# Moving the second batch's step sizes into the first scan period, splitting the first norm, and forming two of three chunk states from high and low parts

**Trace summary.** How to read it: one execution, slowest core, us unless ns; L and a number is a source line. 1 busy time by engine, 2 the same in 40 slices (tenths; PEclk the granted TensorE clock), 3 DMA queues, 4 the chain that set the end, 5 groups by cost and what they waited for, 6 DMA issues and landing times.

```text
span 1900.8 us, 27978 instructions
## 1 busy us (share of the span) xinstructions
PE 1813.6 (95%) x9906; PEld 1468.1 (77%) x9906; DVE 1374.2 (72%) x2142; ACT 1298.7 (68%) x2525; POOL 787.9 (41%) x611
## 2 busy tenths in 40 slices
PE   6788999999999999999999999999999998899997
PEld 5566888887887888787878787888888876677786
DVE  4578878787778778887788787868787868535323
ACT  4677868686768676867788687867777775334342
POOL 2132534343434343444444343444343424355453
PEclk9899999999999999999999999999999999899999
DMA  3335433343335332534252325232534253133342
GB/s 121 147 97 167 129 114 96 120 139 106 120 113 157 106 120 100 169 101 126 101 166 87 123 83 168 83 134 93 176 93 133 92 167 100 40 88 101 113 131 67
DMA packets 134105, 222.68 MB, mean 117 GB/s; under 512 B 11600, under 2 KB 65616, under 8 KB 125520
## 3 DMA queue, kind: packets, MB, share of 16 engines
q1 hardware_dynamic: 133968, 220.91, 36.6%
HBM read 215.62 MB, written 5.24 MB: 116 GB/s over the span
## 4 chain that ended last, share of the span: by engine, by line
PE 79%; ACT 11%; DVE 4%; issue 3%; POOL 2%; DMA 1%; SPq 0%; DVEq 0%; ACTq 0%; POOLq 0%
PE bank L1274 21%; PE bank L1276 20%; PE bank L1275 20%; PE bank L1331 5%; ACT pm L661 4%; PE bank L1341 4%; PE bank L1313 3%; PE bank L1323 3%; ACT sg L691 1%; POOL yT_l L497 1%; ACT sw_h L592 1%; ACT L647 1%; DMA raw<-w_stream 1%; PE bank L1299 1%; ACT x_ch L642 1%
## 5 line engine op out<-in xcount | busy, mean ns | idle before, releaser
L460 POOL TENSOR_TENSOR sw_l<-raw,sw_h 128x512 fp32r<-128x512 f32 x334 | 434.1, 1305 | 808.2 <-ACT sw_h L592 808.0
L1274 PE MATMUL bank<-xT_h,sw_h 128*128 128x512 f32 x1336 | 547.6, 410 | 7.4 <-DVE x_ch L959 3.9
L1276 PE MATMUL bank<-xT_l,sw_h 128*128 128x512 f32 x1336 | 524.9, 393 | 0.0
L1275 PE MATMUL bank<-xT_h,sw_l 128*128 128x512 f32 x1336 | 523.6, 392 | 0.0
L871 DVE SCALAR_TENSOR_TENSOR x_ch<-bank,cpar,x_ch 128x511 f32<-128x511 f32 (+2 forms) x384 | 287.1, 748 | 114.9 <-ACT x_ch L642 105.9
L661 ACT ACTIVATE pm<-pm,gs 128x128 f32<-128x128 f32 x1024 | 320.1, 393 | 0.0
L1274 PEld LDWEIGHTS bank<-xT_h,sw_h 128*128 128x128 f32 x1336 | 253.5, 190 | 70.2 <-issue 16.6
L1275 PEld LDWEIGHTS bank<-xT_h,sw_l 128*128 128x128 f32 x1336 | 253.7, 190 | 56.8 <-issue 7.5
L1276 PEld LDWEIGHTS bank<-xT_l,sw_h 128*128 128x128 f32 x1336 | 252.8, 189 | 55.1
L1274 PE MATMUL bank<-wo_h,yT_h 128*128 128x512 f32 x600 | 242.0, 403 | 16.7 <-POOL yT_l L497 12.9
L642 ACT ACTIVATE x_ch<-bank,cpar 128x512 f32<-128x512 f32 x128 | 99.1, 774 | 207.0 <-PE bank L1276 206.9
(11 more groups left out here) (111 smaller groups left out, 2532.2 us busy)
## 6 DMA issues: line engine op xcount, KB each, us to landing
raw<-w_stream SPq DMA_DIRECT2D x352, 256.0 KB, 4.7
pm<-css SPq DMA_DIRECT2D x64, 1024.0 KB, 4.8
ebc<-ecs SPq DMA_DIRECT2D x96, 256.0 KB, 4.7
raw<-f_stream SPq DMA_DIRECT2D x91, 256.0 KB, 2.8
acc<-x_in SPq DMA_DIRECT2D x8, 256.0 KB, 5.0
gsd<-acc SPq DMA_DIRECT2D x2, 1024.0 KB, 4.9
gs<-gsd SPq DMA_DIRECT2D x16, 128.0 KB, 4.7
x_ch<-x_in SPq DMA_DIRECT2D x8, 256.0 KB, 5.8
```

The source lines that it names most:

```text
L460: pool.tensor_tensor(sw_l[:, d, :], src, sw_h[:, d, :].bitcast(fp32), ALU.subtract).then_inc(s_lo, 1)
L1274: pe.matmul(to, lh, rh, start=first, stop=False)
L1275: pe.matmul(to, ll, rh, start=False, stop=False)
L1276: return pe.matmul(to, lh, rl, start=False, stop=last)
```

**Old kernel.**

| what | value |
|---|---|
| time, median of 3 runs | 1900.92 us (1900.38 to 1908.06) |
| profiled execution: its time / its span | 1902.64 us / 1900.8 us |
| PE busy | 1813.6 us (95%) |
| PE weight load busy | 1468.1 us (77%) |
| DVE / ACT / POOL busy | 1374.2 / 1298.7 / 787.9 us |
| chain that ended last | PE 79%, ACT 11%, DVE 4%, issue 3%, POOL 2%, DMA 1% |

**Task.**

```python
dt = jnp.clip(jax.nn.softplus(dt + dt_bias), DT_MIN, DT_MAX)     # step sizes, [B, S, 128 heads]
dA = jnp.swapaxes(dtc, 2, 3) * A[None, None, :, None]            # per chunk of 128 tokens
cs = jnp.cumsum(dA, axis=-1)
...
xdt = xc * dtc[..., None]
Ydiag = jnp.einsum('bchls,bcshp->bclhp', scores, xdt)
decay_states = jnp.exp(cs[..., -1:] - cs)
states = jnp.einsum('bclhn,bchl,bclhp->bchpn', Bc, decay_states, xdt)
...
out = (yg_g * rstd).reshape(Bsz, S, INTER) * norm_w
return out @ out_proj_w.T
...
x = x + _layernorm(_L0_attn_ref(_layernorm(x, axis=-1), ...), axis=-1)
```

**Modification.**

1. The states of chunks 0 and 1 become three-part products. ACT rounds the first two chunks of the turned B and all of `xdec` to high parts (`keep_b`, `decayed_high`), DVE and GpSimd subtract for the low parts (`low_b`, `decayed_low`), in the buffers `yT_h` and `yT_l`. `states` comes one slice later, and so does the chunk behind it. Chunk 2 keeps the plain product.
2. The second batch's step sizes are made in period 1, steps (1, 0) to (1, 2), beside the scan of unit 0, and are stored at (1, 3). The banks come out of the rotation of the projections.
3. Each quarter of the first input has a semaphore of its own; ACT normalises quarters 2 and 3 while DVE does 0 and 1, and TensorE turns each quarter when it is ready.

The diff, cut to its core:

```diff
...
         c_ch = sb("c_ch", [P, 2, SEQ])
-        b_tok = sb("b_tok", [P, SEQ])
+        b_tok_h = sb("b_tok_h", [P, 2 * CHUNK], f32r)
+        b_tok_l = sb("b_tok_l", [P, 2 * CHUNK], f32r)
+        b_tok = sb("b_tok", [P, CHUNK])
         pm = sb("pm", [P, 2, GH, CHUNK])
...
                         order += [("T", 0, kt) for kt in range(KT)]
-                    order += [s for s in step_slices(t, c) if s[0] != "out"]
+                    slices = [s for s in step_slices(t, c) if s[0] != "out"]
+                    if (t, c) == (1, 0):
+                        slices.insert(0, ("dtp", 1, 0))
+                    if (t, c) == (1, 1):
+                        slices += [("sum", 1, n) for n in range(3)]
+                    if (t, c) == (1, 2):
+                        slices.insert(1, ("turn", 1, 0))
+                    order += slices
                     if c >= 2 and w is not None:
...
+        def step_bank(kind, b, n):
+            if b:
+                return xp_bank((kind, b, n))
+            return {"dtp": bank[4], "sum": bank[5 + n], "turn": bank[3]}[kind]
...
                     load_until(RING[min(RING.index(before[-1]) + SW, len(RING) - 1)])
-                if (t, c) == (1, 0):
+                if (t, c) == (1, 3):
                     store_sets(1)
...
+            def decayed_low(u, c):
+                pool.wait_ge(s_xhi, n_xhi[u, c])
+                pool.tensor_tensor(parts_of(yT_l), xdec[:], parts_of(yT_h).bitcast(fp32), ALU.subtract).then_inc(s_xlo, 1)
...
                         advance(ahead_of(s))
+                        if n == 0 and v is not None:
+                            decayed(v, c)
                         if n == 1 and v is not None:
-                            decayed(v, c)
+                            decayed_low(v, c)
                 else:
...
                     act.wait_ge(s_smm, n_smm[u - 1, NC - 2, 1])
-                act.copy(b_tok[:], m_bank(("btr", u))[:]).then_inc(s_btk, 1)
+                act.copy(b_tok_h[:], m_bank(("btr", u))[:, 0:2 * CHUNK])
+                act.copy(b_tok[:], m_bank(("btr", u))[:, tok(2)]).then_inc(s_btk, 1)
+            def decayed_high(u, c):
+                act.wait_ge(s_xdec, n_xdec[u, c])
+                if c == 0 and u >= 2:
+                    act.wait_ge(s_oh, n_oh[u - 2, NC - 1, 1])
+                if c:
+                    act.wait_ge(s_smm, n_smm[u, 0, 1])
+                act.copy(parts_of(yT_h), xdec[:]).then_inc(s_xhi, 1)
             def y_high(w, c, h):
                 n = n_yhi[w, c, h] - 1
                 act.wait_ge(s_yg, n_yg[w, 4 * h + 3])
                 if n >= YB:
                     act.wait_ge(s_oh, n + 1 - YB)
+                if w + 1 < NU and c == 0:
+                    act.wait_ge(s_smm, n_smm[w + 1, 1, 1])
                 act.copy(yT_h[:, n % YB, :, :], x_ch[:, w % 3, 4 * h:4 * h + 4, tok(c)]).then_inc(s_yhi, 1)
...
                         conv_silu(u, waiting.pop(0))
+                    if n == 1 and v is not None and in_parts(c):
+                        decayed_high(v, c)
                     if n == 4 and follows is not None:
                         decays(*follows)
+                    second_sizes(t, c, n)
                 if not ring:
...
+            def keep_exps(b):
+                for n, r in ((1, R_DEC), (2, R_CD)):
+                    act.wait_ge(s_csm, 3 * b + n + 1)
+                    act.activation(rows(b, r), per_chunk(step_bank("sum", b, n)[:]), ACT.Exp).then_inc(s_dexp, 1)
+                act.wait_ge(s_dtc, N_DTC * b + 6)
+                act.activation(scratch(b, 3), step_bank("sum", b, 0)[:], ACT.Exp).then_inc(s_dexp, 1)
             def keep_sums(b):
-                act.wait_ge(s_dtc, N_DTC * b + 6)
-                act.activation(scratch(b, 3), bank[5][:], ACT.Exp).then_inc(s_dexp, 1)
-                for n, r in ((2, R_DEC), (3, R_CD)):
-                    act.wait_ge(s_csm, 3 * b + n)
-                    act.activation(rows(b, r), per_chunk(bank[4 + n][:]), ACT.Exp).then_inc(s_dexp, 1)
                 act.wait_ge(s_ncm, b + 1)
-                act.copy(rows(b, R_CS), per_chunk(bank[3][:])).then_inc(s_dexp, 1)
+                act.copy(rows(b, R_CS), per_chunk(step_bank("turn", b, 0)[:])).then_inc(s_dexp, 1)
+            def second_sizes(t, c, n):
+                if (t, c, n) == (1, 0, 1):
+                    softplus(1)
+                if (t, c, n) == (1, 1, 0):
+                    keep_dt(1)
+                if (t, c, n) == (1, 1, 3):
+                    keep_exps(1)
+                if (t, c, n) == (1, 2, 1):
+                    keep_sums(1)
...
             advance(RING[0])
+            act.wait_ge(s_less, 1)
+            for j in (2, 3):
+                act.activation(scratch(0, j), acc[:, 0, j, :], ACT.Identity, bias=less[:, j:j + 1], scale=lnr[:, 1, j:j + 1]).then_inc(s_xna, 1)
             for kt in range(KT):
...
             tap_first(0)
+            keep_exps(0)
             keep_sums(0)
...
             tap_first(4)
-            softplus(1)
-            keep_dt(1)
             clamped(0, 0, 0)
             tap_first(5)
             clamped(0, 0, 1)
             tap_first(6)
             clamped(0, 0, 2)
-            keep_sums(1)
             clamped(0, 0, 3)
...
+            def low_b(u):
+                dve.wait_ge(s_btk, u + 1)
+                if u:
+                    dve.wait_ge(s_smm, n_smm[u - 1, 1, 1])
+                dve.tensor_tensor(b_tok_l[:], m_bank(("btr", u))[:, 0:2 * CHUNK], b_tok_h[:].bitcast(fp32), ALU.subtract).then_inc(s_btl, 1)
...
                         seen += 1
+                        if seen == 1 and v is not None and c == 0:
+                            low_b(v)
                         if seen == 2 and v is not None:
                             y_half(v, c, 0)
                         if seen == min(4, len(ring)) and v is not None:
                             y_half(v, c, 1)
+                        if seen == min(5, len(ring)) and v is not None:
                             state(v, c)
-                        if seen == min(5, len(ring)) and v is not None:
+                        if seen == min(6, len(ring)) and v is not None:
                             with_dt(v, c + 1)
...
                 dve.wait_ge(s_csm, 3 * b + 1)
-                dve.tensor_copy(scratch(b, 2), bank[5][:]).then_inc(s_dtc, 1)
+                dve.tensor_copy(scratch(b, 2), step_bank("sum", b, 0)[:]).then_inc(s_dtc, 1)
             T_BANKS = [3, 5, 6, 7]
+            def input_part(j):
+                dve.wait_ge(s_xin0[j], 16)
+                return acc[:, 0, j, :]
+            def first_norm():
+                dve.wait_ge(s_lnr, 1)
+                dve.scalar_tensor_tensor(less[:], mv[:, :, 0], -1.0, lnr[:, 1, :], op0=ALU.mult, op1=ALU.mult).then_inc(s_less, 1)
+                for j, done in ((0, s_xn0), (1, s_xn)):
+                    dve.tensor_scalar(scratch(0, j), acc[:, 0, j, :], mv[:, j, 0:1], lnr[:, 1, j:j + 1], ALU.subtract, ALU.mult).then_inc(done, 1)
             def input_stats(b):
-                dve.wait_ge(s_xin[b], 16 * NC)
+                dve.wait_ge(s_xin1, 16 * NC)
                 stats(("in", b), lambda j: acc[:, b, j, :])
             def input_norm(b):
                 normalise(("in", b), lambda j: scratch(b, j), lambda j: acc[:, b, j, :])
-            input_stats(0)
-            input_norm(0)
+            stats(("in", 0), input_part)
+            first_norm()
             for kt in range(KT):
...
                 token_low(("in", 1), kt, bank[T_BANKS[kt]])
-            taps(0, 2)
-            step_sizes(1)
-            taps(0, 3)
-            taps(0, 4)
-            step_clip(1)
-            taps(0, 5)
-            keep_cumulative(1)
-            taps(0, 6)
-            taps(0, 7)
+            for k in range(2, CT):
+                taps(0, k)
+            second_sizes = {(0, 0): step_sizes, (1, 0): step_clip, (1, 2): keep_cumulative}
             for t in range(1, LAST):
                 for c in range(NC):
-                    step(t, c)
+                    step(t, c, lambda n: second_sizes[c, n](1) if t == 1 and (c, n) in second_sizes else None)
...
                 elif kind == "btr":
-                    pe.wait_ge(s_btk, key[0] + 1)
+                    pe.wait_ge(s_btl, key[0] + 1)
                 elif kind == "xt":
...
             def states(u, c):
-                pe.wait_ge(s_xdec, n_xdec[u, c])
+                if in_parts(c):
+                    pe.wait_ge(s_xlo, n_xhi[u, c])
+                else:
+                    pe.wait_ge(s_xdec, n_xdec[u, c])
                 if c == 0:
-                    pe.wait_ge(s_btk, u + 1)
+                    pe.wait_ge(s_btl, u + 1)
                 for h in range(2):
+                    half = slice(h * HALF, (h + 1) * HALF)
+                    to = m_bank(("st", u, c, h))[:]
                     m_free(("st", u, c, h))
```

(95 more changed lines are left out.)

**Effect.** New time over old: 1.0073, so slower.

| what | before | changed |
|---|---|---|
| time, median (range) | 1903.08 us (1900.38 to 1908.06, 5 runs) | 1917.82 us (1917.32 to 1919.21, 5 runs) |
| ratio, 95% interval | 1 | 1.0073 (1.006 to 1.0086) |
| span of the profiled execution | 1900.8 us | 1917.4 us |
| start of period 2 (DVE's first instruction on unit 1's masked base) | 165.90 us | 162.48 us |
| start of period 16, the same for unit 15 | 1536.69 us | 1551.75 us |

The change made the kernel 0.73% slower. The loss lies between the two starts: fourteen periods of 97.9 us each (1370.8 us) became 1389.3 us, in turns of 98.0 and 100.1 us behind a first one of 102.0.

A forecast was written before the change was run, and what follows sets the result against it. TensorE was taken to bound the scan, busy 99.52 of 100 us in the steady stretch. States 17 us, first norm 3 us and step sizes 6 us net sum to 26 us, so 1875 us, range 1863 to 1888.

The forecast's parts named there:

- The step that failed: In the scan, states of chunks 0 and 1 come one slice later, covering the longer path to them; nothing taken off.
- The room on the other engines: Steady stretch: GpSimd busy 42 and ScalarE 78 of 100 us, so added roundings (about 1.2 us a chunk on ScalarE) fit.
- The gain of the states: Scan, TensorE: two plain products 1.91 us, six parts 1.39 us; 0.52 us a chunk over 32 chunks, about 17 us.
- The first norm: Kernel start: four quarters take 3.81 us on DVE; halved between two engines, with earlier statistics and turning, saves about 3 us.
- The step sizes: Second batch's step sizes: about 16 us leave period 0, about 10 us come back in period 1, net 6 us.
- The slower case that the prediction named: GpSimd-ScalarE round trip delays TensorE's slices 1 us in 32 chunks, period 1 grows 20 us: about 1917 us; slower, 0.04.

**Why the prediction was wrong.**

It forecast 1875 us, from 17 us off the states, 3 us off the first norm and 6 us net off the second batch's step sizes. The kernel took 1917.82 us, 0.73% more than before.

**The main cause: the first two chunks' states, the turning of the next chunk and its scores are issued one slice later.** With the three-part states and all their added work kept and only this order put back, the kernel took 1900.2 us (0.9982 of the kernel before) instead of 1917.8 us (1.0073). With this order alone put into the kernel before, and not one instruction more, it took 1914.8 us (1.006). A slice is one piece of the weight stream with its products; each other engine has work of its own for it. The bank into which TensorE turns the second half of the next chunk is free once DVE has added the state. DVE now does so behind the fifth slice's taps and output weights, and TensorE's turning, waits included, grew from 48.4 to 73.4 us over fourteen periods (to 56.5 us with the order alone). The kernel before had some 0.5 us to spare there: in one of its periods DVE was done with the half that the bank waits for at 772.40 us, and TensorE came to it at 772.94 us.

**The step that failed** is the sentence that the states "come one slice later, which should cover the longer path to them; I take nothing off for it". The later order cost about 17 us. The sentence looked at what stands ahead of the state, not at what hangs on it. Ahead there was little to cover: with the three-part products at the old place the low parts came late seven times between 250 and 1600 us, for 5.7 us in all. Behind it stands a string of waits with a slice less: the state's adding, the turning, the multiplying by dt, the scores, and y two slices into the next step. Putting only the state's adding back on DVE did not help (1915.8 us): TensorE's waits for it fell from 21.5 to 4.8 us, but the scores still stood behind the sixth slice's gate, for which DVE waits for ScalarE (3.24 us in one period with output weights), and TensorE waited for the reductions, gates and y behind them instead.

**The room on the other engines was read from an average.** Busy shares of 78% on ScalarE and 42% on GpSimd were taken as room for the added work. In the periods that load output weights too, ScalarE has hardly any in the first step: in one of them it was busy for 20.7 of 21.9 us in the kernel before, and for 21.8 us in the same stretch of the changed one. There the chain of waits of the changed kernel runs through ScalarE's queue, the added copy (L719) in it (start, duration, what):

```profile
571.54 0.98 ACT pm L696 x3
572.52 0.94 ACT yT_h L719
573.46 0.67 ACT c_ch L677
```

In the kernel before, the chain at this place of the period is TensorE's own products and nothing else. With the order alone it runs through ScalarE's queue as well (762.3 to 784.0 us there), so the later order is enough to bring ScalarE into the chain, and the copy lengthens that stretch. Made beside plain states at the old place, with no product reading its results, the added work cost about 10 us (1908.3 us against 1897.2 us). With the later order it falls on the same string: in a period with output weights DVE's copy of the first state came 22.6 us after the period's first turning, against 21.7 us with the order alone. That ScalarE's added copy, 1.04 us long, is what moved it is read from the timelines; no run took this copy away by itself, and why the later order costs about 17 us with the added work and 11.5 us without it is settled no further than that.

**The gain of the states was mis-sized.** 0.52 us a chunk came from the 1.91 us that two plain products take on the chain. Their end overlaps the slice behind them. By starts, the plain products held TensorE for 1.42 us and slowed the next slice's first product from 0.23 to 0.63 us:

```profile
572.07 1.98 PE L1341 MATMUL bank<-xdec,b_tok 128*128 128x512 f32 x4
573.49 0.79 PE L1274 MATMUL bank<-xT_h,sw_h 128*128 128x512 f32 x1
574.12 0.39 PE L1275 MATMUL bank<-xT_h,sw_l 128*128 128x512 f32 x1
```

So the plain products cost 1.82 us and not 1.91. The parts do go out at the forecast pitch, 0.23 us, about 1.36 us for six:

```profile
479.95 0.39 PE L1357 MATMUL bank<-yT_h,b_tok_h 128*128 128x512 f32 x1
480.18 0.39 PE L1358 MATMUL bank<-yT_h,b_tok_l 128*128 128x512 f32 x1
480.40 0.39 PE L1359 MATMUL bank<-yT_l,b_tok_h 128*128 128x512 f32 x1
```

By these starts a chunk would give back 0.46 us; the first slice product behind y, which the plain states used to follow, now takes about 0.34 us instead of 0.23. Over the 28 chunks of fourteen periods, slices and states together took 8.6 us less in the changed kernel, 0.31 us a chunk, so some 10 us over 32 chunks where 17 were forecast. That these products are cheaper was right. At the old place the time fell from 1908.3 to 1900.2 us when they were used, a little less than their preparation cost, so that even there the parts bring nothing: with plain states and the rest of the change the kernel took 1897.2 us.

**The first norm** was to give 3 us and gave 1.05: the first step-size product started at 18.89 us instead of 19.94 us. TensorE began to turn at 12.69 instead of 14.89 us, but half of that was lost again: each quarter now goes into all four banks, and none is full before the last quarter, so ScalarE's first copy began at 15.73 us, 3.0 us behind the start of the turning; before, the copies ran beside it. The chain at the start (start, duration, what):

```profile
9.84 1.22 DVE less L1173
11.05 1.50 DVE x_ch L1175
12.69 3.02 PE bank L1553 x13
16.35 2.49 DVE xT_l L1134 x4
```

The new small product `less`, four columns wide, took 1.22 us of DVE's time ahead of its quarters.

**The step sizes** went nearly as forecast: with plain states the moved step sizes and the first norm together took the time to 0.997, about 6 us, where 9 were forecast. By DVE's first instruction of period 1 in that run (73.5 us instead of 91.4), period 0 lost 17 us beside the first norm's one, where 16 were forecast, and period 1 took 12 us back (74.5 to 86.4 us), where 10 were: 5 us net instead of 6.

**The slower case that the prediction named**, 1917 us, is the measured time, but only in part its reason. It had the round trip of the low parts hold up the queues by 1 us in 32 chunks and 20 us of growth in period 1. The added work does cost some 10 us, and period 1 grew by 13.7 us (from 74.5 to 88.2). The largest share, about 17 us, is the later order, which it did not name; that the number fits is luck.

**What to carry to other kernels.**

When a change issues a result later so that its inputs are ready, count the slack of what hangs on the result as well: which buffer it frees, who waits for that, and what its consumer's queue holds ahead of it. Take room on an engine from the stretch in which the work lands, in the worst period, since an average of 78% busy hid a step with none. A step's own cost is read from start to start of what follows, not from its busy time.

**What the runs showed of the hardware.**

The scores on DVE (two operands in SBUF) took 1225 ns each in the kernel before and 1466 ns in the changed one; with the order alone changed, on the same data and with no added work, 1476 ns. One place in the kernel before (DVE), and then in the changed kernel (DVE, GpSimd):

```profile
581.81 2.35 DVE L916 TENSOR_TENSOR pm<-pm,cb 128x1024 f32<-128x1024 f32 x2
```

```profile
589.84 3.45 DVE L985 TENSOR_TENSOR pm<-pm,cb 128x1024 f32<-128x1024 f32 x2
```

```profile
588.52 1.35 POOL L487 TENSOR_TENSOR sw_l<-raw,sw_h 128x512 fp32r<-128x512 f32 x1 [5.60 <-ACT sw_h L627]
590.15 2.05 POOL L487 TENSOR_TENSOR sw_l<-raw,sw_h 128x512 fp32r<-128x512 f32 x1 [0.28 <-ACT sw_h L627]
```

Two scores took 3.45 us against 2.35 us in the kernel before, and GpSimd's subtraction took 2.05 us where its mean in the kernel before is 1.305 us: each slowed the other, just because the later slice put them side by side. The Trainium skill, page "SBUF — State Buffer", section "SBUF: two separate sides", says that a GpSimd instruction that reads SBUF and a DVE instruction with two inputs in SBUF lock a shared port pair for whole instructions, one fully blocking the other. By that rule the trace agrees: the subtraction ended 1.15 us behind the end of the first score (592.20 and 591.05 us), and the second score 1.08 us behind the end of the subtraction (593.28 us). With the old order and all of GpSimd's added work the scores took 1234 ns, so it was the place, not the amount of work, that brought the collision.

By the timelines the collision is a part of what the later order costs. In the periods of the changed kernel that load output weights DVE runs from these scores to the add of the same chunk's state with 0.3 us idle in 20.5 us, in the mean of seven, so their 1.1 us reach the add for which TensorE's next turning waits; with the order alone it is 0.5 us in 20.2 us. No run keeps the later order without the collision, so its share of the 17 us is not shown.
